# Second feed-forward of a two-layer cross-attention kernel: one normalisation, a transposed down product, group masks, and one block with the attention

## The chip, the cores and the metric

The kernel runs on one core of a Trainium2 chip. The metric is the device time of one execution in microseconds (us), from launch to end; lower is better. The kernel is written by hand for five engines (TensorE, VectorE, ScalarE, GpSimd, called POOL here, and SyncE, called SP), with semaphores between them. Each engine executes its own list of instructions in order.

## The reference

The input x is 32 batches of 128 rows and 128 columns, in f32. Four stages each add to x: cross-attention 0, feed-forward 0 (two of eight experts and a shared one), cross-attention 1, feed-forward 1. The change concerns the last:

```
x = x + _L1_xattn_ref(_layernorm(x), ctx_1024, w_q, w_k, w_v, w_o)
x = x + _L1_ffn_ref(_layernorm(x), Wg, ln_scale, ln_bias, W1, b1, W2, b2)

def _L1_ffn_ref(xt, Wg, ln_scale, ln_bias, W1, b1, W2, b2):   # 8 experts, hidden width 32
    top1 = argmax(xt @ Wg.T)                                  # one expert for each row
    xhat = (xt - mean(xt)) * rsqrt(var(xt) + 1e-5)            # a second normalisation
    for e in range(8):
        h = gelu((xhat * ln_scale[e] + ln_bias[e]) @ W1[e] + b1[e])
        y += (top1 == e) * (h @ W2[e] + b2[e])
    return y
```

The eight hidden layers of 32 are together 256 wide, two blocks of 128. All experts are computed for all rows and a mask keeps one.

## The kernel before

x lies in on-chip memory as one 128 x 128 tile for each batch. `GB` = 4 batches make a group, and there are `G` = 8 groups. `build` runs the constants, `attention(0)`, `ffn0`, `attention(1)` and `ffn1`, each of the four in an `nc.Block` of its own: all engines meet between two of them.

`attention(1)` runs a software pipeline over `t` from -17 to 35. Batch b has its score products and maxima at t = b, its exponentials at t = b + 2, its division at t = b + 3 and its addition to x (`add_x`, L563) at t = b + 4. The negative t fill the pipeline: VectorE adds the gathered rows of feed-forward 0 (`routed`, L500) and takes statistics there, SP issues the copies that build the stacked keys and queries (`stack`, L286).

`ffn1` (L1370) runs one step per group. VectorE takes mean and variance of x (`statistics`, L1480), POOL forms the inverse deviation, VectorE writes the normalised tile `xt` (`norm`, L1490), and the same again on `xt` gives `xh`. TensorE transposes both, 4 + 4 tiles (`transposes`, L1571, by `transpose_in`, L187), ScalarE copies both out (`inputs`, L1440). `logits` (L1579) multiplies the transposed `xt` by the gate, `route` (L1513) finds the largest of eight with four `max` and four `max_index` and writes a mask of 8 columns per tile. Four transposes turn it, ScalarE copies it twice (`masks`, L1455: f32 and bf16), and two bf16 products spread the 8 rows over the 256 hidden ones (L1620). `up` (L1587) makes the hidden layer, ScalarE applies gelu, VectorE multiplies by the spread mask (L1553). The down product (L1628 to L1634) takes, for each of the four tiles, a column block of the masked hidden layer as the stationary operand, so that its result lies like x; VectorE adds it (L1563), SP stores the group.

The order within a step on TensorE is mask transposes, input transposes of the next group, spread, logits and up of the next group, down. `group_steps` (L72) runs the first two steps, a loop over the middle ones, and the last two. The eight weight loads of the stage, and the folding of `ln_scale` into W1 and of `ln_bias` into b1, stand at the beginning of `ffn1`'s own block.

Of the kernel before, what the change touches and what calls it, by code (L numbers as in the profile page):

```python
# [24 lines left out]
P = 128  # L25
B = 32
# [8 lines left out]
E1, H1 = 8, 32  # L35
SLOTS = 3
# [35 lines left out]
def group_steps(eng, step):  # L72

    step(0, 0)
    step(0, 1)
    with eng.Fori(1, G // 2 - 1) as i:
        step(i, 0)
        step(i, 1)
    step(G // 2 - 1, 0)
    step(G // 2 - 1, 1)  # L80


def has_group(i, par, ahead):

    return not isinstance(i, int) or 0 <= 2 * i + par + ahead < G


class Kernel:
# [17 lines left out]

    def wait_apart(self, eng, *counts):


        counts = [(sem, value if isinstance(value, int) else eng.to_reg(value)) for sem, value in counts]  # L110
        eng.wait_ge(self.const_done, CONSTS)
        for sem, value in counts:
            wait(eng, sem, value)
# [4 lines left out]
    def build(self):  # L118
        nc = self.nc
        with self.ctx:  # L120
# [34 lines left out]
            self.ffn1()  # L155
# [39 lines left out]
    def attention(self, l):  # L195
# [20 lines left out]
        with ExitStack() as local:  # L216
# [24 lines left out]
            rest = [sb(f"rest_{n}", [P, GT]) for n in "qk"]  # L241
            w_q, w_qs, w_k, w_ks, w_v, w_o = (self.attn_w[:, n] for n in range(6))
# [22 lines left out]
            with nc.Block() as block:  # L265

                @block.sync
                def _(sp):
# [11 lines left out]
                    load_c(1)  # L280
                    if l == 0:
                        for g in range(1, G):
                            sp.dma_start(self.x[:, bass.ts(g, GB)], self.ins["x"][:, bass.ts(g, GB)],
                                         ).then_inc(x_in[g], 16)
# [25 lines left out]

# [84 lines left out]

# [91 lines left out]


                @block.vector
                def _(dve):  # L490
# [90 lines left out]

                    for t in range(FIRST, B + 4):
# [22 lines left out]
                        if 0 <= t < B:  # L605
                            maxima(t, 2)
                            maxima(t, 3)
                        if t in (-12, -8):
                            head_columns(t // 4 + 4)


                @block.tensor
                def _(pe):
# [89 lines left out]
                    def transpose_u(b):  # L703
                        pe.wait_ge(s["u_out"], b + 1)
                        wait(pe, s["x_add"], b)
# [10 lines left out]
                    for t in range(FIRST, B + 4):  # L716
                        if t < 0:
                            for n in range(WARM):
                                nc.tensor.matmul(ps[:, TAIL_BANK, bass.ts(n % GB, P)], self.ident16[:], self.ident16[:],
                                                 start=True, stop=True)  # L720
                        for w, offset in ((1, K_AT), (0, Q_AT)):
# [37 lines left out]
                        if 0 <= t - 3 < B:  # L759
                            transpose_y(t - 3)  # L760

# [608 lines left out]
    def ffn1(self):  # L1370
        nc, ps = self.nc, self.psum
        s = self.sems("f1", """w_in w_folded fold_mm bias expand stats mv veps rstd xt xstats xmv xveps xrstd xh
            xt_tr xh_tr xtT xhT logit_mm logit top8 idx idxf mask mask_tr maskT mask16 up gelu spread hm down out
            out_dma""")
        XT_BANK, XH_BANK, UP_BANK, SPREAD_BANK, DOWN_BANK, MISC_BANK = 0, 1, 2, 4, 6, 7
        NB1 = E1 * H1 // P
        xt, xh = self.xn, self.hat
        xtT, xhT = self.xT, self.cT

        with ExitStack() as local:  # L1380
            def sb(name, shape, dtype=F32):
                return local.enter_context(nc.sbuf_tensor(f"f1_{name}", shape, dtype))

            w1 = sb("w1", [P, E1, H1])
            w1s = sb("w1s", [P, E1, H1])
            lns = sb("lns", [P, E1])
            lnb = sb("lnb", [P, E1])
            b1 = sb("b1", [P, NB1])
            b1e = sb("b1e", [P, NB1])
            w2 = sb("w2", [P, NB1, P])  # L1390
            b2 = sb("b2", [E1, P])
            wg = sb("wg", [P, E1])
            expand = sb("expand", [E1, NB1 * P])
            expand16 = sb("expand16", [E1, NB1 * P], BF16)
            bn = sb("bn", [P, 2, GB, 6])
            mv = sb("mv", [P, 2, GB, 2])
            veps = sb("veps", [P, 2, GB])
            rstd = sb("rstd", [P, 2, GB])
            logit = sb("logit", [P, GB, E1])
            top8 = sb("top8", [P, GB, E1])  # L1400
            idx = sb("idx", [P, GB, E1], U32)
            idxf = sb("idxf", [P, GB, 1])
            mask = sb("mask", [P, GB, E1])
            maskT = sb("maskT", [E1, GT])
            mask16 = sb("mask16", [E1, GT], BF16)
            hg = sb("hg", [P, 2, NB1, GT])
            hm = sb("hm", [P, NB1, GT])

            def cols(ap, j):
                return ap[:, j * P:(j + 1) * P]  # L1410

            with nc.Block() as block:  # L1412
                @block.sync
                def _(sp):
                    pairs = ((w1, "f1_w1"), (lns, "f1_lns"), (lnb, "f1_lnb"), (b1, "f1_b1"), (w2, "f1_w2"),
                             (b2, "f1_b2"), (wg, "f1_wg"), (expand, "f1_expand"))
                    for dst, name in pairs:
                        sp.dma_start(dst[:], self.ins[name]).then_inc(s["w_in"], 16)
                    with sp.Fori(0, G) as g:
                        sp.wait_ge(s["out"], g + 1)  # L1420
                        sp.dma_start(self.out[:, bass.ts(g, GB)], self.x[:, bass.ts(g, GB)]).then_inc(s["out_dma"], 16)
# [280 lines left out]
```

## Time and profile before

| | us |
|---|---|
| device time, median of 3 runs | 925.22 |
| lowest and highest of the 3 | 920.69, 929.68 |
| the profiled execution | 921.03 |
| its span, first to last instruction | 919.30 |
| TensorE matmul busy in the span | 725.9 (79%) |
| VectorE busy | 569.7 (62%) |
| ScalarE busy | 508.4 (55%) |
| POOL busy | 325.8 (35%) |

The times of stages and steps come from the span; the profiled execution is 1.73 us longer than its span. The profile gives TensorE's granted clock as a share of full speed: 1.00 is 2.4 GHz, 0.50 is 1.2 GHz, and a value between is a mean over a stretch with both. Matmuls are pipelined, so their busy times overlap; distances between starts tell more.

### The profile page before, as it was taken

What the parts mean: (1) busy time and instruction counts of PE and PEld (TensorE: products, weight loads), DVE (VectorE), ACT (ScalarE), POOL (GpSimd) and SP (SyncE); (2) the same over time, 40 slices, a digit from 0 to 9 for tenths busy, and PEclk for the clock granted to TensorE, in tenths of its full rate; (3) what the DMA queues carried; (4) which work ended last, traced back from release to release, by engine and by line L of the source; (5) the groups of instructions that cost most, each with busy time, mean ns of one, the idle gap of its engine ahead of it and who ended that gap; (6) DMA issues with size and microseconds to landing.
All of it is one profiled execution on the core that took longest, in us unless ns stands there. A gap on an engine that the chain in (4) does not pass through costs nothing. (4 is left out here: it accounts for less than half of the span.)

```text
span 919.3 us, 19721 instructions
## 1 busy us (share of the span) xinstructions
PE 725.9 (79%) x6654; PEld 541.7 (59%) x6678; DVE 569.7 (62%) x1521; ACT 508.4 (55%) x811; POOL 325.8 (35%) x507
## 2 busy tenths in 40 slices
PE   5779999994787212799999996464888799957997
PEld 4546666663765101688888885342555576634664
DVE  6788887773884102555555555646888776735882
ACT  4358888883475103655555565123677688832431
POOL 5665454213727772000000002666655421112220
PEclk9999999997588555999999997777999999976997
DMA  4586655611003211211121112467256455000000
GB/s 149 86 149 122 118 104 96 117 32 48 24 19 110 72 51 46 62 56 48 46 70 48 47 48 72 86 103 132 68 89 95 88 70 71 2 14 0 35 23 35
DMA packets 69248, 63.27 MB, mean 69 GB/s; under 512 B 7938, under 2 KB 60452, under 8 KB 69156
## 3 DMA queue, kind: packets, MB, share of 16 engines
q1 hardware_dynamic: 55716, 48.93, 26.9%
q0 software_dynamic: 4096, 8.40, 3.5%
q10 hardware_dynamic: 9344, 4.72, 1.8%
q8 instruction: 57, 0.93, 0.5%
q14 instruction: 35, 0.29, 0.1%
HBM read 21.16 MB, written 15.66 MB: 40 GB/s over the span
## 5 line engine op out<-in xcount | busy, mean ns | idle before, releaser
L559 DVE TENSOR_REDUCE a_negmax<-psum 128x4 f32<-128x512 f32 x256 | 164.5, 685 | 7.0 <-PE psum L663 5.0
L432 ACT ACTIVATE temp<-psum 128x1024 f32<-128x1024 f32 x128 | 131.1, 1024 | 26.9 <-PE psum L674 14.0
L1216 DVE TENSOR_TENSOR f_h_lo<-psum,f_h_hi 128x512 fp32r<-128x512 f32 x71 | 49.1, 692 | 83.1 <-ACT f_h_hi L1024 83.1
L663 PE MATMUL psum<-a_k_stack,a_q_stack 96*128 96x256 bf16 x512 | 82.3, 280 | 14.9 <-DVE a_negmax L559 14.7
L688 PE MATMUL psum<-temp,a_v_st 128*18 128x128 f32 x2048 | 82.9, 280 | 7.3 <-ACT temp L432 3.1
L674 PE MATMUL psum<-a_q_stack,a_k_stack 128*128 128x128 bf16 x1024 | 79.7, 221 | 4.3 <-ACT temp L432 3.0
L674 PEld LDWEIGHTS psum<-a_q_stack,a_k_stack 128*128 128x128 bf16 x1024 | 61.0, 98 | 27.5 <-issue 27.0
L937 POOL DMA_INDIRECT xs<-scratch,slots x64 | 64.3, 1005 | 35.1 <-issue 35.1
L688 PEld LDWEIGHTS psum<-temp,a_v_st 128*18 128x18 f32 x2048 | 47.1, 98 | 49.7 <-issue 40.0
L317 POOL MEMSET a_nm_cols<- 128x256 bf16 x2 | 0.6, 311 | 213.0 <-POOLq L105 213.0
L370 POOL CAST a_nm_cols<-a_negmax 128x16 bf16<-128x16 f32 x64 | 13.5, 211 | 174.1 <-DVE a_negmax L559 173.5
L641 PE MATMUL psum<-scratch,attn_w 128*128 128x512 f32 x96 | 57.1, 679 | 22.6 <-issue 13.4
L327 POOL DMA_INDIRECT a_yg<-ys,slots x64 | 64.8, 1013 | 16.4 <-issue 15.1
L447 ACT ACTIVATE a_q_stack<-psum 32x1024 bf16<-32x1024 bf16 x64 | 65.0, 1016 | 4.1 <-PE psum L696 2.6
L1172 DVE TENSOR_TENSOR f_h_lo<-f_hid,f_h_hi 128x512 fp32r<-128x512 f32 x32 | 21.2, 695 | 71.0 <-remote 50.5
L1017 ACT ACTIVATE f_hid<-psum 128x512 f32<-128x512 f32 x71 | 42.6, 600 | 39.0 <-PE psum L1327 38.9
L663 PEld LDWEIGHTS psum<-a_k_stack,a_q_stack 96*128 96x128 bf16 x512 | 44.6, 100 | 29.0 <-DVE a_negmax L559 19.7
L565 DVE TENSOR_TENSOR x<-psum,x 128x128 f32<-128x128 f32 x64 | 18.6, 290 | 57.8 <-PE psum L700 51.7
L190 PE MATMUL psum<-ident,scratch 128*128 128x128 f32 x192 | 32.2, 301 | 23.9 <-DVE scratch L1496 13.3
L1345 PE MATMUL psum<-f_w,f_h_hi 128*128 x284 | 50.9, 300 | 0.0
L1249 PE MATMUL psum<-f_x_hi,f_ws_hi 128*128 128x512 f32 x32 | 15.8, 495 | 42.4 <-issue 29.2
L1351 PE MATMUL psum<-f_w,f_h_lo 128*128 x284 | 45.6, 283 | 0.0
(220 smaller groups left out, 1784.3 us busy)
## 6 DMA issues: line engine op xcount, KB each, us to landing
a_k_stack<-a_k_parts SPq DMA_DIRECT2D x192, 64.0 KB
a_q_stack<-a_q_parts SPq DMA_DIRECT2D x96, 128.0 KB
xs<-zeros ACTq DMA_DIRECT2D x8, 576.0 KB, 4.5
f_w_in<-in_f_w SPq DMA_DIRECT2D x18, 256.0 KB
scratch<-xs SPq DMA_DIRECT2D x18, 256.0 KB, 3.1
ys<-scratch SPq DMA_DIRECT2D x17, 256.0 KB, 2.4
scratch<-in_ctx SPq DMA_DIRECT2D x16, 256.0 KB, 4.3
x<-in_x SPq DMA_DIRECT2D x8, 256.0 KB, 6.2
```

Of the source, the lines that this page charges most:

```text
L327: pool.indirect_dma_start(yg[:, b % YG, n], None, self.ys[:], bass.IndirectOffsetOnAxis(self.slots[:, b, n:n + 1], 0),).then_inc(gathered[ ...
L432: nc.scalar.activation(pt[:, unit].rearrange("p a b t -> p (a b t)"), ps[:, P2_BANK:P2_BANK + 2].rearrange("p a n -> p (a n)"), ACT.Exp, s ...
L447: nc.scalar.activation(rows, nm_psum[STACK_ROWS:P].unsqueeze(1).to_broadcast([MAX_ROWS, BLK, P]), ACT.Copy).then_inc(s["nm_out"], 1)
L559: nc.vector.tensor_reduce(negmax[:, b % 2, :, 2 * unit:2 * unit + 2].rearrange("p n b -> p b n"), ps[:, P1_BANK + unit % 2].rearrange("p ( ...
L641: nc.tensor.matmul(ps[:, A_BANK], weights[w][swapped], (self.xT, self.cT)[w][:, g % 2], start=True, stop=True).then_inc(s["mm_" + qk[w]], 1)
L663: last = nc.tensor.matmul(ps[:, P1_BANK + unit % 2, 2 * j * P:2 * (j + 1) * P], q_cols(b, blk, STACK_ROWS), k_cols(b, blk, STACK_ROWS, sli ...
L674: last = nc.tensor.matmul(ps[:, P2_BANK + par, bass.ts(j, P)], k_cols(b, blk, P, par), q_cols(b, blk, P), start=True, stop=True)
L688: last = nc.tensor.matmul(ps[32 * j:32 * j + V_COLS, PV_BANK, bass.ts(half, P)], v_st[:, b % 2, c0:c0 + V_COLS], pt[:, half, par, j], star ...
L937: pool.indirect_dma_start(self.xs[:], bass.IndirectOffsetOnAxis(self.slots[:, b, n:n + 1], 0), xn[:, b], None,).then_inc(self.scattered, 16)
L1216: nc.vector.tensor_tensor(h_lo[:, n % 2], ps[:, H_BANKS[n % 2]], h_hi[:, n % 2], ALU.subtract,).then_inc(s["bh_lo"], 1)
L1345: nc.tensor.matmul(bank[:, 0:2 * P], h_hi[:, k % 2, bass.ts(hb, P)], w[:, e, c:c + 2 * P], start=hb == 0, stop=False)
L1351: last = nc.tensor.matmul(bank[:, 0:P], h_lo[:, k % 2, bass.ts(hb, P)], w[:, e, c:c + P], start=False, stop=hb == HB - 1)
```

## The change

`ffn1` is replaced by functions that `attention(1)` calls inside its own block, so nothing separates the two stages but semaphores.

- One normalisation. The variance of the normalised tile follows from the first, so the two are one: POOL forms `(var * (1 + eps) + eps * eps) ** -0.5` and VectorE writes one tile `xh`. The logits use it too. Statistics of the first two groups, and their norms, are placed in the attention's last t on VectorE (t = 32 to 34), those of the third behind its loop.
- The down product is transposed: the stationary operand is W2, the moving one the masked hidden layer of all four tiles, 512 columns. ScalarE copies the result out (`copy_out`), TensorE transposes it back in four tiles (`back`), VectorE adds.
- The bias row b2 is taken as three bf16 parts under one zero row block (32 rows), one bf16 product of 512 columns.
- The mask: maximum, compare with it, times rank, maximum, compare, five operations on all four tiles; the last writes four copies of the 8 columns in bf16. Four bf16 transposes, one copy.
- The loads are issued by SP behind the second context load of the attention; the folding runs at t = 0 on VectorE, TensorE and POOL, and ScalarE issues three small transfers for b2 at t = 4.
- Loops are written out, and TensorE's order in a step is transposes of group t, logits t-1, down t-2, mask transposes t-1, up t-1, back t-2, spread t-1.

The core of the diff:

```diff
             self.attention(1)
-            self.ffn1()
@@ attention, SP: behind load_c(1)
+                    if l == 1:
+                        self.ffn1_load(sp)
@@ attention, VectorE, inside the loop over t
+                        if l == 1 and t == 0:
+                            self.ffn1_weights_dve(dve, TAIL_BANK)
+                        if l == 1 and t >= B:
+                            if t - B < 2:
+                                first_statistics(t - B)
+                            if t - B >= 1 and t - B < 3:
+                                first_norm(t - B - 1)
...
+                    if l == 1:
+                        first_statistics(2)
+                        self.ffn1_dve(dve, s["x_add"], A_BANK, P2_BANK, TAIL_BANK)
@@ POOL, t == 0: ffn1_weights_pool; ScalarE, t == 4: ffn1_weights_act; TensorE, t == 0: ffn1_weights_pe
+    def ffn1_weights_act(self, act):
+        f = self.f1
+        act.wait_ge(f.s["b2_low"], 1)
+        act.wait_ge(f.s["b2_zero"], 1)
+        for part in range(3):
+            act.dma_start(f.b2_rows[E1 * (part + 1):E1 * (part + 2)], f.b2_parts[:, part]).then_inc(f.s["b2_rows"], 16)
@@ ffn1_pool
+            nc.gpsimd.tensor_scalar(f.veps[:, g % 2], f.mv[:, g % 2, :, 1], 1.0 + EPS_LN, EPS_LN * EPS_LN,
+                                    ALU.mult, ALU.add).then_inc(f.s["veps"], 1)
@@ ffn1_act
+        copy_xT(0)
+        for t in range(1, G + 2):
+            if t < G:
+                copy_xT(t)
+            if t >= 2:
+                copy_out(t - 2)
+            if t - 1 < G:
+                copy_mask(t - 1)
+                gelu(t - 1)
@@ ffn1_dve
+        def route(g):
+            dve.wait_ge(f.s["logit_mm"], g + 1)
+            nc.vector.tensor_reduce(f.top[:], logit, AX, ALU.max).then_inc(f.s["top"], 1)
+            dve.wait_ge(f.s["top"], g + 1)
+            nc.vector.tensor_tensor(f.eq[:], logit, f.top[:].unsqueeze(2).to_broadcast([P, GB, E1]), ALU.is_equal,
+                                    ).then_inc(f.s["eq"], 1)
...
+        for t in range(1, G + 2):
+            if t >= 2:
+                gated(t - 2)
+            if t - 1 < G:
+                route(t - 1)
+            if t + 2 < G:
+                statistics(t + 2)
+            if t + 1 < G:
+                norm(t + 1)
+            if t >= 2:
+                add_x(t - 2)
@@ ffn1_pe
+        def down(g):
...
+            nc.tensor.matmul(ps[:, DOWN_BANK], f.b2_rows[:], f.maskT[:], start=True, stop=False)
+            for blk in range(NB1):
+                pe.wait_ge(f.s["hm"], NB1 * g + blk + 1)
+                last = nc.tensor.matmul(ps[:, DOWN_BANK], f.w2[:, blk], f.hm[:, blk], start=False, stop=blk == NB1 - 1)
+            last.then_inc(f.s["down"], 1)
...
+        transposes(0)
+        for t in range(1, G + 2):
+            if t < G:
+                transposes(t)
+            if t - 1 < G:
+                logits(t - 1)
+            if t >= 2:
+                down(t - 2)
+            if t - 1 < G:
+                transpose_mask(t - 1)
+                up(t - 1)
+            if t >= 2:
+                back(t - 2)
+            if t - 1 < G:
+                spread(t - 1)
```

## Rows read from the trace of the kernel before

**Rows 1.** Windows: start:end, length, busy us (instructions) per engine, granted clock, DMA share, GB/s

```profile
566.40:631.40 65.00, 30.43 (x232) 23.57 (x232) 37.12 (x86) 18.05 (x21) 45.65 (x49) 0.71 0.60 108
...
640.00:817.00 177.00, 153.52 (x2049) 104.41 (x2048) 131.47 (x306) 134.55 (x194) 67.36 (x139) 0.97 0.41 66
...
715.50:718.00 2.50, 0.21 (x4) 0.09 (x2) 0.44 (x2) 0.48 (x1) 0.95 (x1) 1.00 0.66 123
718.00:720.00 2.00, 1.72 (x14) 1.25 (x14) 1.55 (x5) 1.95 (x3) 0.00 (x0) 0.74 0.54 112
...
810.00:817.00 7.00, 4.20 (x51) 2.44 (x50) 1.97 (x7) 2.72 (x5) 0.00 (x0) 1.00 0.00 0
...
846.00:850.00 4.00, 4.00 (x26) 3.12 (x25) 1.23 (x5) 0.49 (x1) 0.00 (x0) 1.00 0.00 0
...
859.00:868.00 9.00, 8.64 (x49) 5.81 (x49) 7.83 (x42) 3.39 (x6) 2.52 (x4) 1.00 0.08 29
```

**Rows 2.** Timeline, TensorE, 868 to 880: start, us, line, operation, count, idle before

```profile
868.34 0.60 PE L1612 MATMUL psum<-ident,f_mask 128*8 128x128 f32 x4
868.77 1.04 PE L190 MATMUL psum<-ident,scratch 128*128 128x128 f32 x8
870.17 0.60 PE L1620 MATMUL psum<-f_mask,f_expand 8*128 8x512 bf16 x2 [0.36 <-ACT f_mask L1460]
870.70 1.06 PE L1583 MATMUL psum<-f_wg,scratch 128*128 128x8 f32 x8
871.61 1.96 PE L1591 MATMUL psum<-scratch,f_w1s 128*128 128x512 f32 x4
873.50 0.48 PE L1630 MATMUL psum<-f_b,f_maskT 8*128 8x128 f32 x2
873.92 0.71 PE L1632 MATMUL psum<-f_w,f_hm 128*128 128x128 f32 x4
...
877.63 0.60 PE L1612 MATMUL psum<-ident,f_mask 128*8 128x128 f32 x4
```

**Rows 3.** Timeline, 816 to 832: TensorE, and the copy behind its first transposes

```profile
821.32 1.11 PE L190 MATMUL psum<-ident,scratch 128*128 128x128 f32 x4 [4.80 <-DVE scratch L1496]
...
822.47 0.60 ACT L1443 ACTIVATE scratch<-psum 128x512 f32<-128x512 f32 x1 [6.49 <-PE psum L190]
...
826.80 1.87 PE L1583 MATMUL psum<-f_wg,scratch 128*128 128x8 f32 x8
828.53 3.48 PE L1591 MATMUL psum<-scratch,f_w1s 128*128 128x512 f32 x4
```

**Rows 4.** Timeline, VectorE: the last addition of the attention and of the feed-forward

```profile
816.56 0.29 DVE L565 TENSOR_TENSOR x<-psum,x 128x128 f32<-128x128 f32 x1 [1.27 <-PE psum L700]
...
916.03 0.69 DVE L1563 TENSOR_TENSOR x<-psum,x 128x512 f32<-128x512 f32 x1 [6.91 <-PE psum L1632]
```

**Rows 5.** Groups by line and form, 838 to 906, VectorE: busy us, mean ns, idle before

```profile
L1553 DVE TENSOR_TENSOR f_hm<-f_hg,psum 128x512 f32<-128x512 f32 x14 | 9.0, 684 | 3.9 <-PE psum L1620 3.9
L1496 DVE TENSOR_SCALAR scratch<-scratch,f_mv,f_rstd 128x128 f32<-128x128 f32 x27 | 7.5, 344 | 0.0
L1483 DVE BATCH_NORM_STATS2 f_bn<-scratch 128x6 f32<-128x128 f32 x24 | 5.2, 282 | 0.2
L1487 DVE BATCH_NORM_AGGREGATE f_mv<-f_bn 128x2 f32<-128x6 f32 x48 | 4.6, 157 | 1.1
...
L1563 DVE TENSOR_TENSOR x<-psum,x 128x512 f32 x4 | 2.8, 692 | 2.0 <-PE psum L1632 2.0
...
L1530 DVE TENSOR_TENSOR f_mask<-iota,f_idxf 128x32 f32<-128x32 f32 x7 | 1.3, 192 | 0.2
```

**Rows 6.** Timeline, VectorE: the attention's first maxima; the folding in the feed-forward

```profile
631.37 2.68 DVE L559 TENSOR_REDUCE a_negmax<-psum 128x4 f32<-128x512 f32 x4
...
825.29 1.26 DVE L1536 TENSOR_SCALAR f_w1s<-f_w,f_lns 128x32 f32<-128x32 f32 x8
```

**Rows 7.** Timeline, ScalarE's queue: a DMA issue in the first attention

```profile
99.67 0.37 ACTq L485 DMA_DIRECT2D xs<-zeros  x1
```

## What the change was predicted to do

> **What bounds the kernel now.** I read four views. First the windows, which cut the span into the stages: second attention until about 817 us, second feed-forward from there to the end. The reader is to see that inside the feed-forward TensorE is busy 8.64 of 9.00 us at a granted clock of 1.00 (the 2.4 GHz level), VectorE 7.83, ScalarE 3.39 [rows 1]: in its steady part TensorE is the bound, with VectorE second. Then TensorE's timeline of one step, where the eight groups repeat [rows 2]: from one mask transpose at 868.34 to the next at 877.63 is 9.29 us, and the only wait in it is 0.36 us for the mask copy in front of the spread. Third, the rows at the lower clock level (1.2 GHz) at the beginning of the stage [rows 3], and VectorE's last addition of either stage [rows 4]. That of the second attention starts at 816.56, the program ends at 919.30, so the stage costs 102.5 us; I count from 816.5 as 102.8. At its beginning TensorE idles 4.80 us for the first normalised tile [rows 3] and runs at the lower level; the upper one is back at 846 [rows 1].
>
> **The step, part by part (TensorE).** By start-to-start times in [rows 2]: mask transposes 0.43, eight input transposes 1.40 until the spread with the 0.36 us wait in it (1.04 busy), spread 0.53, logits 0.91, up 1.89, down 4.13 (four pairs of 0.42 + 0.62). Sum 9.29.
> - *Down product.* Removed: four tiles, each two passes with the bias row and four with the hidden halves. Added: one bf16 product with 512 columns for the bias (half a spread, which has two such: 0.27) and two f32 products with 512 columns, the shape of the up product, so 1.89. 2.16 instead of 4.13.
> - *Transposes.* One normalisation leaves four transposes (0.52) instead of eight; four come back for the output (0.52). Nothing gained but the place.
> - *Mask.* Four transposes on bf16 rather than f32: unknown in this shape; at most 0.43 as now, at least half of it. I take 0.3, between them.
> - Logits, up and spread stay: 0.91, 1.89, 0.53 (a 32-row mask instead of an 8-row one; no row separates row counts, and I leave it at 0.53).
>
> New step: 0.52 + 0.91 + 2.16 + 0.3 + 1.89 + 0.52 + 0.53 = 6.83; I use 6.8, with 6.5 and 7.3 as ends.
>
> **Is it covered by the other engines?** VectorE per step by [rows 5]: two gated products 1.37, statistics 4 x 0.28 + 4 x 0.16 = 1.76 at most (the timeline overlaps them to less), normalisation 4 x 0.34 = 1.38, addition 0.69. The new route is five small operations; four have the size of the mask row (0.19), the fifth writes 128 values per partition, for which the nearest row is one of the tile operations (0.28 to 0.34). 4 x 0.19 + 0.3, with four waits on its own results of some 0.05, gives 1.3. Sum 6.5 busy, just under TensorE's 6.8; with the second normalisation gone it was 7.83 plus idle before. The order counts: in a step VectorE does gated(t-2), route(t-1), statistics, norm, then waits for the back transposes. Measured from the start of TensorE's step, gated ends at 1.4 and route at 2.7, while TensorE reaches the mask transposes at 0.52 + 0.91 + 2.16 = 3.6: 0.9 us to spare. The mask copy is then done by 4.8, and the spread comes at 6.3: the wait of 0.36 vanishes, since up and back now lie in between. ScalarE has two gelus and three copies instead of four, so less than its 3.39 us. The output's copy (0.60 by the copy row [rows 3]) lies under the up product. The back transposes end near 6.3, add_x takes 0.69, so gated(t-1) begins at 7.0, 0.2 us after TensorE's next step began; the down product waits for it only 1.43 us into that step, so it still fits.
>
> **Fill.** Statistics and norm of the first two groups move into the last steps of the attention, where VectorE waits 1.27 us in front of its last addition [rows 4]. I cost them at 0.3 us there (the norm of one group slightly overruns one such gap); without the gaps they would cost two times 1.76 + 1.38, 6.3. So the 4.80 us wait in front of the first transpose goes, and the second round of statistics and norm with it. What is left is a chain: transposes, copy 0.60, transposes, logits, route 1.3, mask transposes, copy, up, spread. At the lower level by [rows 3]: 1.11 + 0.60 + 1.11 + 1.87 + 1.3 + 0.6 + 3.48 + 1.0 (twice 0.53) = 11.1. At the upper level: 0.52 + 0.60 + 0.52 + 0.91 + 1.3 + 0.3 + 1.89 + 0.53 = 6.6, plus hops of 0.1, some 7.5. The clock is at 1.00 until 817 [rows 1] and fell there in a 4.80 us idle stretch; it also stood at 0.74 behind the pause of 715.5 to 718 with 0.21 us of work [rows 1]. The new chain has idle pieces of at most 1.5 us. I take 10, nearer the low level.
>
> **Steps and end.** Seven steps at 6.8 are 47.6. If the clock is low when they start, as it now is until shortly before 846 [rows 1], the first costs up to 6.4 more (a step at the low level is 1.11 + 1.87 + 4.0 + 0.6 + 3.48 + 1.11 + 1.0 = 13.2); I take 2.5. The end: gated 1.4, last half of down 0.9 to 1.7, copy 0.6, back 0.5 to 1.1, addition 0.69, and from the addition's end (916.03 + 0.69 = 916.72) to 919.30 the store, 2.6 [rows 4]: 7 to 8.3, I take 8.
> Sum 10 + 47.6 + 2.5 + 8 = 68.1 against 102.8: 34.7 us saved; between 62 (all warm) and 77 (7.3 per step, all low).
>
> **What is added to the attention.** *VectorE* at its first tile: the folding of w1 (1.26 [rows 6]) and five small operations at 0.2 to 0.3, 2.6 us, behind the four maxima at 631.37 [rows 6]. TensorE's next score products and the next maxima queue behind it. That stage has VectorE at 131 of 177 us [rows 1], so there is room to catch up; between 0 and 2.6, I take 1.5. *SP* issues eight loads behind the second context load, in front of a load that has to wait for TensorE anyway: hidden. They move 0.28 MB (by their shapes, two of 128 KB and six small ones) into a stretch that runs 108 GB/s at a DMA share of 0.60 [rows 1]: if all of it stood in the way, 2.6 us; if none, 0. I take 0.2, as the share is far from full. The Trainium skill (DMA: Bandwidth & Descriptors, Issuing engines are not separate DMA queues) says that transfers started by different engines run on the same 16 DMA engines and interleave. By that rule alone the gathers that POOL issues there would be held up by these loads, the sum would be 2.4 us longer. *ScalarE* issues three small transfers, 0.37 each [rows 7], 1.1 us once; its 134.55 of 177 us leave room, 0 to 1.1, I take 0, with that room as cover. *POOL* gets five small operations of the same size as VectorE's, 1 us, with 67 of 177 us busy: 0. With the 0.3 at the end: 2.0, ends 0 and 7.
>
> **Sum.** 921.03 (the profiled execution, span 919.30) - 34.7 + 2.0 = 888.3. The median before, 925.22, is 4.2 above that execution; by it the same difference gives 892.5. I forecast **888**.
>
> **Rivals.**
> - *A, the forecast:* TensorE sets a step of 6.5 to 7.3. 0.76.
> - *B, VectorE becomes the bound.* The sums are close (6.5 against 6.8). If the small operations cost 0.4 each with their waits, VectorE's step is 7.5, and since the next gated product stands behind the addition, which stands behind the back transposes, some of TensorE's time adds: 8.0. 7 x 1.2 = 8.4 more, 897. For it: VectorE runs in order and has two waits on TensorE per step. Against: the spare 0.9 us and 1.2 us above. 0.10.
> - *C, the preparation costs the attention its full bound*, 7 to 9 instead of 2: 895. For it: the attention's beginning is a chain of gathers and VectorE. Against: it is paid once, and later steps have slack. 0.08.
> - *D, slower: the clock stays low.* If TensorE stayed at 1.2 GHz for all seven steps: 11.1 + 7 x 13.2 + 8.3 = 111.8, 9.0 more than before, with the 2.0 932. It decides from the fifth low step on (32.7 / 6.4). For it: the chain that fills the pipeline is full of short waits and its rows are at the low level now [rows 3]. Against: before, with waits of the same kind, the level came back within a step of unbroken work (1.00 from 846 on [rows 1]). 0.02. The Trainium skill (Perfetto Trace Analysis, Matmul Optimizations) says that the matrix engine scales with its utilisation, so that products should run back to back in batches. By that rule a busier step keeps the high level, which the steady rows bear out.
> - *E:* several low steps and C together, 916 to 925, no measurable change. 0.04.
>
> **Chances and range.** Within 1% is about what a measurement of this kernel can tell from no change. Faster by over 1%: A, B, C, 0.94; same 0.04; slower 0.02. Range 878 to 901: below, all warm with nothing lost (921 - 41 = 880, with a little for a faster step); above, B or C by the median's base (897 + 4.2). That leaves out about 2 in 10.
>
> **What the profile would show.** The first transposes of the feed-forward within 1 us of the attention's last product; a period of 6.5 to 7.3 between mask transposes; no wait before the spread; the w2 product as four passes of 512 columns in about 1.9 us; at most 2 us of shift in the attention's end (817 now). Wrong if the period is 8 with TensorE waiting for VectorE (B), if the attention ends after 821 (C), or if the granted clock stays near 0.5 after the first step (D).

## Result and profile after

The changed kernel takes 886.28 us (median of 10 runs, 881.38 to 892.59), the kernel before 924.35 beside it (10 runs). The ratio is 0.962, with a 95% interval of 0.957 to 0.967: faster. Ratios and their intervals leave out executions that took over 1.5% longer than the fastest of the same kernel, so they are not the quotients of the medians. Forecast were 888 and a range of 878 to 901.

The profiled execution took 885.25 us, its span 883.5. Windows of the span (columns as in [rows 1]), which answer to those of before:

```profile
818.00:824.00 6.00, 4.16 (x18) 3.70 (x18) 2.30 (x15) 1.19 (x2) 1.20 (x2) 0.50 0.01 3
824.00:828.46 4.46, 4.16 (x10) 1.63 (x11) 2.41 (x13) 2.04 (x3) 1.20 (x2) 0.64 0.00 2
...
835.50:842.35 6.85, 6.85 (x33) 3.64 (x32) 5.13 (x21) 3.04 (x5) 1.21 (x2) 1.00 0.10 38
```

In a steady step (the last row) TensorE is busy all the time at a granted clock of 1.00, VectorE 5.13 of 6.85 us, where the kernel before had 8.64 and 7.83 of 9.00 [rows 1]. The clock falls to 0.50 at the seam of the two stages, from about 817 on, and is back at 1.00 shortly after 827; before, it was back between 845 and 846.

TensorE's timeline: the attention's last product, the fill, and one steady step, which answers to [rows 2].

```profile
817.92 0.80 PE L702 MATMUL psum<-attn_w,a_yT 128*128 128x128 f32 x2 [0.37 <-ACT a_yT L441]
818.51 1.06 PE L170 MATMUL psum<-ident,a_f_xh 128*128 128x128 f32 x4
820.35 1.09 PE L170 MATMUL psum<-ident,a_f_xh 128*128 128x128 f32 x4 [0.78 <-ACT a_f_xT L1487]
821.23 1.72 PE L1612 MATMUL psum<-a_f_wg,a_f_xT 128*128 128x8 f32 x8
824.30 0.61 PE L1628 MATMUL psum<-ident,a_f_mask 128*32 128x128 bf16 x4 [1.36 <-DVE a_f_mask L1563]
824.84 3.16 PE L1622 MATMUL psum<-a_f_xT,a_f_w1s 128*128 128x512 f32 x4
...
828.46 0.66 PE L170 MATMUL psum<-ident,a_f_xh 128*128 128x128 f32 x4
...
839.14 0.40 PE L1628 MATMUL psum<-ident,a_f_mask 128*32 128x128 bf16 x4
839.46 1.99 PE L1622 MATMUL psum<-a_f_xT,a_f_w1s 128*128 128x512 f32 x4
841.28 0.60 PE L170 MATMUL psum<-ident,a_f_outT 128*128 128x128 f32 x4
841.82 0.60 PE L1639 MATMUL psum<-a_f_maskT,a_f_expand_rows 32*128 32x512 bf16 x2
842.35 0.66 PE L170 MATMUL psum<-ident,a_f_xh 128*128 128x128 f32 x4
842.84 0.96 PE L1612 MATMUL psum<-a_f_wg,a_f_xT 128*128 128x8 f32 x8
843.73 0.39 PE L1650 MATMUL psum<-a_f_maskT,a_f_b_rows 32*128 32x512 bf16 x1
844.05 1.98 PE L1653 MATMUL psum<-a_f_hm,a_f_w 128*128 128x512 f32 x4
845.96 0.40 PE L1628 MATMUL psum<-ident,a_f_mask 128*32 128x128 bf16 x4
```

The first transposes stand right behind the attention's last product (818.51), where the kernel before waited 4.80 us [rows 3]. From mask transposes to mask transposes it is 6.82 us, and the timeline lists no wait in front of the spread. VectorE's last addition of the attention ends at 819.04, so the new stage takes 64.46 us to the end of the span, the old one 102.45 (816.85 to 919.30). Divided at the mask transposes (the first at 831.84 before, the second at 849.82, the eighth at 905.44; now 824.30, 832.32 and 872.86) the difference falls into four parts:

| part of the stage | before | after | saved |
|---|---|---|---|
| last addition to first mask transposes | 14.99 | 5.26 | 9.73 |
| first to second mask transposes | 17.98 | 8.02 | 9.96 |
| second to eighth, six steps | 55.62 | 40.54 | 15.08 |
| eighth to the end | 13.86 | 10.64 | 3.22 |
| sum | 102.45 | 64.46 | 37.99 |

Half of the gain is in the fill and the first step, not in the steady steps. Of the first step's 9.96 some 3 are its shorter work (9.29 against 6.82 - 0.53, as the first step has no transposes back); the rest is waiting and the lower clock level.

What was put into the attention, on VectorE and ScalarE:

```profile
632.15 2.68 DVE L550 TENSOR_REDUCE a_negmax<-psum 128x4 f32<-128x512 f32 x4
...
634.88 1.28 DVE L1443 TENSOR_SCALAR a_f_w1s<-a_f_w,a_f_lns 128x32 f32<-128x32 f32 x8
...
638.61 2.68 DVE L550 TENSOR_REDUCE a_negmax<-psum 128x4 f32<-128x512 f32 x4
```

```profile
659.29 2.55 ACTq L1468 DMA_DIRECT2D a_f_b_rows<-a_f_b_parts  x3
661.95 0.60 ACT L408 ACTIVATE a_k_parts<-psum 128x512 bf16<-128x512 f32 x1 [2.44 <-issue]
```

From the first maxima to the second it is 6.46 us (before: 631.37 to 636.30, 4.93), because VectorE's preparation stands between. The three transfers for b2 hold ScalarE's queue for 2.55 us. At the seventh maxima the attention is 3.65 us behind before (38.68 against 35.03 from the first), at its end 1.4 (186.89 against 185.48). From the attention's start to its last addition it took 250.31, before 250.48. The two profiled executions lie 35.8 us apart: 38.0 saved in the stage, 0.2 in the attention, and 2.36 lost because the attention starts later in this one, behind work that the change doesn't touch.

### The profile page after: what moved, and what is told of

It reads as the page before. It is cut to its first block and busy times, and to the rows that moved or that the text cites. A ratio compares the mean times of both kernels' runs of the same rounds, so it can differ in the third digit from the quotient of the medians.

```text
span 883.5 us, 19033 instructions
## 1 busy us (share of the span) xinstructions
PE 706.6 (80%) x6502; PEld 521.3 (59%) x6526; DVE 545.8 (62%) x1349; ACT 505.7 (57%) x802; POOL 318.4 (36%) x495
## 5 line engine op out<-in xcount | busy, mean ns | idle before, releaser
L643 PE MATMUL psum<-scratch,attn_w 128*128 128x512 f32 x96 | 59.6, 706 | 19.0 <-issue 6.4
L312 POOL DMA_INDIRECT a_yg<-ys,slots x64 | 65.9, 1029 | 16.3 <-issue 15.3
L435 ACT ACTIVATE a_q_stack<-psum 32x1024 bf16<-32x1024 bf16 x64 | 65.1, 1017 | 4.7 <-PE psum L698 3.1
L1025 ACT ACTIVATE f_hid<-psum 128x512 f32<-128x512 f32 x71 | 42.6, 600 | 40.3 <-PE psum L1335 40.1
L976 ACT ACTIVATE f_h_hi<-f_hid 128x512 fp32r<-128x512 f32 x32 | 19.6, 627 | 55.3 <-issue 30.5
L1017 ACT ACTIVATE f_x_hi<-psum,f_nw 128x128 fp32r<-128x128 f32 x71 | 26.1, 369 | 34.1 <-PE psum L1323 34.1
```

The source lines that it names most:

```text
L312: pool.indirect_dma_start(yg[:, b % YG, n], None, self.ys[:], bass.IndirectOffsetOnAxis(self.slots[:, b, n:n + 1], 0),).then_inc(gathered[ ...
L435: nc.scalar.activation(rows, nm_psum[STACK_ROWS:P].unsqueeze(1).to_broadcast([MAX_ROWS, BLK, P]), ACT.Copy).then_inc(s["nm_out"], 1)
L643: nc.tensor.matmul(ps[:, A_BANK], weights[w][swapped], (self.xT, self.cT)[w][:, g % 2], start=True, stop=True).then_inc(s["mm_" + qk[w]], 1)
```

## Experiments

Each run changes the kernel after. Attention lengths scatter by several us from run to run where nothing in them differs (first maxima to last addition 183.8 to 189.7), so I read the stage from the attention's last addition to the end of the span, in the profiled execution of each run; its undisturbed steps repeat to 0.02 us. The after kernel has 64.46 there.

| run | stage, us | device time, us (runs) | ratio to before, 95% |
|---|---|---|---|
| down in four tiles, bf16 bias | 79.79 | 902.38 (4) | 0.966 to 0.990 |
| down in four tiles, f32 bias | 107.08 | 927.60 (10) | 0.998 to 1.009 |
| statistics and norm twice | 65.62 | 890.1 (2) | 0.957 to 0.978 |
| old route | 69.29 | 887.81 (2) | 0.956 to 0.974 |
| two blocks | 73.52 | 889.04 (4) | 0.963 to 0.975 |
| f32 tiles, up first | 104.63 | 930.91 (4) | 1.007 to 1.019 |
| bf16 tiles, up first | 85.32 | 900.48 (4) | 0.970 to 0.984 |
| a wait before down | 81.11 | 888.59 and 902.90 (2) | not taken |
| f32 tiles, wait filled | 90.77 | 909.88 (10) | 0.982 to 0.991 |
| a wait before down, filled | 76.96 | 896.18 (2) | 0.961 to 0.985 |
| filled waits, early preparation | 61.25 | 880.44 (4) | 0.949 to 0.965 |
| the same, both tables early | 61.29 | 877.62 (6) | 0.945 to 0.955 |

### The down product, undone in two ways

```diff
-            nc.tensor.matmul(ps[:, DOWN_BANK], f.b2_rows[:], f.maskT[:], start=True, stop=False)
...
+            pe.wait_ge(f.s["hm"], NB1 * (g + 1))
+            for j in range(GB):
+                out = ps[:, DOWN_BANK, bass.ts(j, P)]
+                nc.tensor.matmul(out, f.maskT[:, bass.ts(j, P)], f.b2_rows[:], start=True, stop=False)
+                for blk in range(NB1):
+                    last = nc.tensor.matmul(out, f.hm[:, blk, bass.ts(j, P)], f.w2[:, blk], start=False,
+                                            stop=blk == NB1 - 1)
...
+                nc.tensor.matmul(out, f.mask32[:, bass.ts(j, P)], f.b2[:], start=True, stop=False)
```

`copy_out` and `back` are gone. The last line is the second run's bias: `f.b2` and an f32 copy of the mask by ScalarE.

> Undoes the transposition of the down product alone: four tiles, each one bf16 product with the 32-row bias and two f32 products of 128 columns, no copy out, no back transposes, the addition reads the down bank. Theory of the record's sum, with the change's own rows: what made the old down product dear was its two f32 passes for the bias (0.42 a tile, 1.68 a step); with the bf16 bias the four tiles cost about 4 x (0.1 + 0.62) = 2.9, the present down and back 2.29 + 0.54 = 2.8, so the period stays at 6.9 to 7.1 (now 6.82), and the end gets shorter by a copy and four transposes (1.3); device time within 2 us of the changed kernel. Rival: the transposition itself saves the 1.97 of the old step (4.13 to 2.16), less the 0.52 for the way back: then the period is 8.2 to 8.3 and the time 9 to 10 us longer.

> As the kernel before it (down product in four tiles), and the bias taken as one f32 row block again (8 rows, with an f32 copy of the mask by ScalarE), so the old down product inside the new order. If the bias is the dear part: down 4.13, period 0.52 + 0.91 + 4.13 + 0.33 + 1.82 + 0.53 = 8.2 to 8.3, eight steps give about 9 to 11 us more than with the bf16 bias. Rival: the period stays near that of the bf16 bias (within 0.3), because the dear part of the old down product was the tiles.

Both expectations fell. TensorE's timeline with the f32 bias, the third step between mask transposes and the beginning of the fourth:

```profile
855.86 0.96 PE L1617 MATMUL psum<-a_f_wg,a_f_xT 128*128 128x8 f32 x8
857.10 0.46 PE L1661 MATMUL psum<-a_f_b,a_f_mask 8*128 8x128 f32 x2 [0.28 <-DVE a_f_hm L1576]
857.49 0.71 PE L1663 MATMUL psum<-a_f_w,a_f_hm 128*128 128x128 f32 x4
858.13 0.62 PE L1661 MATMUL psum<-a_f_b,a_f_mask 8*128 8x128 f32 x2
858.67 1.22 PE L1663 MATMUL psum<-a_f_w,a_f_hm 128*128 128x128 f32 x4
859.82 0.79 PE L1661 MATMUL psum<-a_f_b,a_f_mask 8*128 8x128 f32 x2
...
864.11 3.78 PE L1627 MATMUL psum<-a_f_xT,a_f_w1s 128*128 128x512 f32 x4
...
869.21 0.96 PE L1617 MATMUL psum<-a_f_wg,a_f_xT 128*128 128x8 f32 x8
870.25 0.46 PE L1661 MATMUL psum<-a_f_b,a_f_mask 8*128 8x128 f32 x2
870.63 0.71 PE L1663 MATMUL psum<-a_f_w,a_f_hm 128*128 128x128 f32 x4
...
872.59 0.79 PE L1661 MATMUL psum<-a_f_b,a_f_mask 8*128 8x128 f32 x2
```

The first tile runs at the upper level (0.46 and 0.71 us), the third at the lower (0.79), and the up product takes 3.78 instead of 1.98. The clock falls 1 to 1.5 us behind a wait of 0.28 us that stands in front of down. It falls in down in each of the first four steps, which take 12.8 to 13.8 us, in the first three behind waits of 0.66, 0.33 and 0.28 us. In the fourth it falls too, at 872, though the timeline lists no wait there: from the start of the logits to that of down it is 1.04 us, against 0.89 from the logits to the bias product in the steady step of the changed kernel. With the bf16 bias it falls once among the later steps. The undisturbed ones take 7.74, not 7.0: 3.18 for the four tiles, and a wait of 0.33, since the gelu of that step is no longer covered by the transposes back. So undoing the down product alone, bias and all, gives back the whole gain, and more of it through the clock than through its own length. I had not priced that at all.

### Normalisation twice, old route, two blocks

The three edits, in this order; the last puts all engines' parts of the feed-forward, and the first statistics and norms, into a block behind the attention's.

```diff
+            for j in range(GB):
+                last = nc.vector.bn_stats(f.bn2[:, g % 2, j], self.x[:, GB * g + j])
...
-            nc.vector.tensor_reduce(f.top[:], logit, AX, ALU.max).then_inc(f.s["top"], 1)
+            nc.vector.tensor_copy(f.logit[:], logit).then_inc(f.s["top"], 1)
+            for j in range(GB):
+                last = nc.vector.max(f.top8[:, j], f.logit[:, j])
...
+            if l == 1:
+                with nc.Block() as block:
```

> Adds VectorE work only: every statistics and norm of the feed-forward is issued twice, the second into buffers that nobody reads (0.86 + 0.38 + 1.08 = 2.3 us for each group; the output is unchanged). VectorE has 5.1 of 6.82 us busy per step. Theory: it would become the bound at 7.4 busy plus its waits for TensorE, so a period of 7.6 to 8.3 in the steps that still normalise a group, 5 to 9 us in all; the second normalisation would have kept much of the old step. Rival: VectorE's 1.5 us wait for the back transposes and the slack in front of the mask take it, period below 7.1.

The rival came closer: 7.02 a step, VectorE without a pause, 1.2 us in the stage. Summed busy times had given 7.4, but the rows overlap. VectorE is the bound in this run, by a hair: in the new order VectorE's work for a second normalisation costs 0.2 us a step. What its chain through POOL and its four more transposes would add, no run shows.

> Undoes the five small operations alone: copy of the logits, four max, four max_index, cast, compare (the four copies of the mask stay). By the old kernel's rows that is about 0.8 us longer on VectorE between the logits and the mask; the mask transposes now come 0.67 us behind the mask. Theory: period 6.8 to 7.0, and about 0.8 us more in the fill, 1 to 3 us in all. Rival: the route is on the chain of every step, period 7.6, 7 us in all.

The steps are unchanged, 6.82. Of the 0.8 us, 0.6 show in the fill (first mask transposes 5.87 us behind the last addition instead of 5.26). The stage is 4.8 longer, since the low level lasted longer and the first step took 12.0 us instead of 8.0. That can't be put down to the old route: the low level at the seam lasted 10 us in the changed kernel (817 to 827) and in the run with a wait before down, but 20 in the run with that wait filled (both below), whose instructions are the same for the first 15 of them. The spare 0.67 us of the expectation are those of the last step; in the steady ones it is 0.94.

> Undoes the overlap alone: the feed-forward's steps stand in a block of their own behind the attention, so the engines meet first, and the first statistics and norms come behind that meeting (weights and folding stay inside the attention). Theory of the record: the 4.8 us idle of the kernel before comes back, less one of two normalisations: 3 to 5 us from the last addition to the first transposes and a longer low phase, 5 to 9 us in all, 891 to 895; steps unchanged at 6.82. Rival: the fill is bound by its own chain of copies and route, and the norms under the attention's end save under 2 us.

```profile
813.14 1.12 PE L170 MATMUL psum<-ident,a_f_xh 128*128 128x128 f32 x4 [4.58 <-DVE a_f_xh L1547]
```

The wait of the kernel before comes back, as the theory has it: 4.58 us in front of the first transposes, and the first mask transposes 10.1 us behind the last addition, 4.9 later. The steps are 6.82. The stage is 9.1 us longer, but 4.0 of that lie in the first step (12.0 instead of 8.0 at the lower level) and are open to the same doubt as in the old route. The device times show 3 us, and the four executions lie 9 us apart.

### Is it the order, the tiles, or the wait?

```diff
             if t - 1 < G:
                 logits(t - 1)
+                up(t - 1)
             if t >= 2:
                 down(t - 2)
             if t - 1 < G:
                 transpose_mask(t - 1)
-                up(t - 1)
```

> The run with the down product in four tiles and f32 bias (927.6) lost the whole gain, and its granted clock fell to 0.50 in each of its first steps about 1 us after down began, behind eight narrow logit products and a 0.33 us wait. Here the same instructions, and TensorE's order alone is changed: up stands between logits and down, as in the kernel before. Theory (order): narrow logit products, the wait and short tile products in one row let the clock fall; with up between them it stays at 1.00, period 0.49 + 0.90 + 1.9 + 4.15 + 0.33 + 0.53 = 8.3, device time about 896 to 899. Rival (the tiles alone): the many 128-column products of down themselves let it fall, wherever they stand: period again 12 to 13 in most steps, 918 or more.

> The down product in four tiles with the bf16 bias (902.4), again with up between logits and down. Theory (order): no low phase after the fill, no wait for the hidden layer, period 0.49 + 0.90 + 1.9 + 3.18 + 0.33 + 0.53 = 7.3 instead of 7.74; device time 888 to 891, so that the transposition by itself is worth 0.5 us a step. Rival (tiles alone): low phases remain, 895 or more.

The theory of order fell: 104.63 us, steps of 9.0 to 14.5. But the edit had moved the wait, not removed it. Now the mask's copy has no cover and TensorE waits 0.68 us in front of the spread; the clock falls in the logits or the up product behind it. With the bf16 bias the undisturbed steps take 8.0, and others 9.2 to 9.7 (its profiled execution was the slowest of the four and is read for this pattern alone). So these two runs don't acquit the tiles, but they bring the wait under suspicion: it has moved, and the fall with it.

```diff
             if t - 1 < G:
                 spread(t - 1)
+            if t >= 2:
+                back(t - 2)
...
+            pe.wait_ge(f.s["hm"], NB1 * (g + 1))
             nc.tensor.matmul(ps[:, DOWN_BANK], f.b2_rows[:], f.maskT[:], start=True, stop=False)
```

> The changed kernel with its transposed down product and the same instructions, but the transposes back stand behind the spread and the bias product waits for the whole masked hidden layer, so that TensorE waits about 0.6 us behind the logits in every step. Theory (order, dense products behind the wait): the clock stays at 1.00, period 7.4 to 7.5, 890 to 893. Rival (the wait is what lets the clock fall): granted clock near 0.5 behind the wait in several steps, period 9 or more in them, 898 or more.

```profile
844.29 0.37 PE L1651 MATMUL psum<-a_f_maskT,a_f_b_rows 32*128 32x512 bf16 x1 [0.84 <-DVE a_f_hm L1572]
844.59 1.98 PE L1654 MATMUL psum<-a_f_hm,a_f_w 128*128 128x512 f32 x4
846.51 0.40 PE L1628 MATMUL psum<-ident,a_f_mask 128*32 128x128 bf16 x4
...
852.00 0.45 PE L1651 MATMUL psum<-a_f_maskT,a_f_b_rows 32*128 32x512 bf16 x1 [0.84 <-DVE a_f_hm L1572]
852.39 3.55 PE L1654 MATMUL psum<-a_f_hm,a_f_w 128*128 128x512 f32 x4
855.87 0.40 PE L1628 MATMUL psum<-ident,a_f_mask 128*32 128x128 bf16 x4
```

Here down is the transposed product of 512-column passes, and still the clock falls behind a wait of 0.84 us, in every second step: w2 takes 1.98 us in one step, 3.55 in the next, and the steps alternate between 7.71 and 9.36. So it takes no tiles for that, and the rival of the expectation holds. If it is the wait, it must help to fill it (15 products here, 7 in the f32 tiles):

```diff
+            for i in range(15):
+                nc.tensor.matmul(ps[:, DOWN_BANK, bass.ts(i % GB, P)], self.ident16[:], self.ident16[:],
+                                 start=True, stop=True)
             pe.wait_ge(f.s["hm"], NB1 * (g + 1))
```

> The run with a 0.84 us wait in front of the transposed down product (stage 81.1 us; its steps alternate between 7.7 and 9.4 us, the clock falling in every second one), and TensorE computes fifteen dummy bf16 products of 128 columns in that wait. Theory W: the clock stays at 1.00 and every step takes 7.7 us, stage 71 to 74 us. Rival (the order of spread and back is what lets it fall, not the wait): the steps alternate as before, stage 80 or more.

```profile
851.90 0.96 PE L1612 MATMUL psum<-a_f_wg,a_f_xT 128*128 128x8 f32 x8
852.72 1.00 PE L1651 MATMUL psum<-ident 128*128 128x128 bf16 x15
853.64 0.38 PE L1654 MATMUL psum<-a_f_maskT,a_f_b_rows 32*128 32x512 bf16 x1
853.96 1.98 PE L1657 MATMUL psum<-a_f_hm,a_f_w 128*128 128x512 f32 x4
855.87 0.40 PE L1628 MATMUL psum<-ident,a_f_mask 128*32 128x128 bf16 x4
```

All six steps now take 7.64 to 7.69, at 1.00. The stage is at 77.0, above the 71 to 74 expected, because its fill, whose waits are not filled, ran at the lower level (first step 13.4). The device times of two executions each (888.59 and 902.90 unfilled, 900.63 and 891.74 filled) can't show the difference.

> The run with the down product in four tiles and f32 bias (927.6), and in its 0.33 us wait in front of down TensorE computes seven dummy bf16 products of 128 columns into the bank that down overwrites. Theory W (a short wait in each step is what lets the granted clock fall, 1 to 2 us behind it): the clock stays at 1.00 after the fill, mask transposes follow each other in 8.6 to 8.8 us (now 9.0 to 13.8), and the stage from the attention's last addition to the end shrinks from 107.1 to 78 to 84 us. Rival (the many short products of down themselves): the clock falls in most steps as before, stage 100 or more.

```profile
889.97 1.06 PE L1617 MATMUL psum<-a_f_wg,a_f_xT 128*128 128x8 f32 x8
890.88 0.55 PE L1659 MATMUL psum<-ident 128*128 128x128 bf16 x7
891.66 0.48 PE L1664 MATMUL psum<-a_f_b,a_f_mask 8*128 8x128 f32 x2 [0.23 <-DVE a_f_hm L1576]
892.07 0.71 PE L1666 MATMUL psum<-a_f_w,a_f_hm 128*128 128x128 f32 x4
892.72 0.60 PE L1664 MATMUL psum<-a_f_b,a_f_mask 8*128 8x128 f32 x2
893.25 1.22 PE L1666 MATMUL psum<-a_f_w,a_f_hm 128*128 128x128 f32 x4
```

Four steps in a row take 8.78 to 8.79, where the same instructions without the dummies took 9.9 to 13.0. The clock falls three times behind down's start, each time 0.5 to 2 us behind a wait that the seven dummies left open: 0.27 us at 834.44, 0.23 at 891.66, as shown, and 0.88 at 904.75. Because of these and the fill the stage is at 90.8, not below 84; 16.3 less than unfilled, with more instructions. Without a wait, the tiles of 128 columns held the upper level in four steps out of four. So in both arrangements the falls go with the wait, with order and tiles unchanged: the wait is shown to take part in them. It is not the whole cause, as many steps have such a wait and no fall, and the fourth step of the f32 tiles a fall without a listed wait.

### Filling the start

`warm` is called with 7, 10 and 5 in the attention's last steps, with 11 and 20 in the fill. The last line is the second run's alone, at t = 0.

```diff
+                    def warm(n):
+                        pe.wait_ge(s["negmax"], 4 * B)
+                        for i in range(n):
+                            nc.tensor.matmul(ps[:, P1_BANK, bass.ts(i % GB, P)], self.ident16[:], self.ident16[:],
+                                             start=True, stop=True)
...
+                        if l == 1 and t == -2:
+                            self.ffn1_weights_early(dve)
...
+                        if l == 1 and t == B + 2:
+                            nc.scalar.activation(self.f1.dummy[:], self.zero[:], ACT.Gelu, bias=self.f1.b1e[:, 0:1],
...
+                            nc.scalar.activation(self.f1.dummy2[:], self.zero[:], ACT.Exp, scale=SCALE,
```

> The changed kernel with three edits at its two ends, to be read apart in the trace. (1) Dummy bf16 products fill TensorE's waits in the attention's last steps and in the fill (7 to 20 at five places). (2) VectorE's part of the weight preparation stands two steps earlier, where it waits 4.3 us for gathered rows, and ScalarE's three transfers at t = 0, where it is idle for 10.8 us. (3) ScalarE loads the gelu table while it waits at the attention's end. Theory of clock: the clock stays at 1.00 through the fill; first to second mask transposes 6.9 to 7.3 us (now 8.02), the last addition to the first mask transposes 4 to 4.6 (now 5.26), stage 61 to 62.5 (now 64.46). Theory of preparation: the attention from its start to its last addition gets 2 to 4 us shorter than 250.3, if the preparation's 2.1 us on VectorE and 2.5 us of transfers count in full; if later waits absorb them, as the record has it, it stays within 1 us. Device time 879 to 885.

```profile
...
816.00:820.00 4.00, 3.75 (x46) 3.55 (x46) 2.41 (x14) 1.27 (x3) 1.20 (x2) 1.00 0.00 0
820.00:824.00 4.00, 3.78 (x23) 1.84 (x21) 2.90 (x16) 1.96 (x3) 1.20 (x2) 1.00 0.00 2
824.00:828.00 4.00, 4.00 (x20) 2.17 (x19) 3.83 (x19) 1.49 (x3) 0.49 (x2) 1.00 0.00 0
```

The clock stays at 1.00 across the seam. The first mask transposes come 3.66 us behind the last addition (after: 5.26), and the first step takes 6.39 (8.02; it has no transposes back yet). Both are below what was expected; the stage takes 61.25. From the first maxima to the second it is 4.93 again, as before the change, to the seventh 34.67 (after: 38.68), to the last addition 182.0, less than in any of the eleven runs with the preparation in the old place. But the expectation counted from the attention's start, and from there it is 247.4 (after: 250.3), with two of the eleven at 246.2 and 247.4, too: start to first maxima takes 65.4 here, 62.0 to 65.1 in the eleven. That the earlier preparation shortens the attention as a whole is not shown.

> The version with the filled waits, the early preparation and the early gelu table (880.4), and ScalarE also loads its table for the exponentials ahead, at t = 0 where it idles 10.9 us (a dummy exponential of one column), instead of in front of the first exponential of the second attention, where TensorE then waits 1.9 us. Theory (the filled, early parts hold): stage from the last addition to the end 61 to 62 us with the clock at 1.00; first to second group of maxima 4.93 us, first to seventh 34.7 as in the version before or down to 33.4 if the table load was on the chain; device time 877 to 882, the ratio to the kernel before 0.950 to 0.958, below the changed kernel's 0.957 to 0.967. Rival: the 880.4 was scatter of four executions, the median comes back to 884 or more; and the table load is absorbed by later waits, no change at the seventh maxima.

```profile
645.48 0.61 PE L684 MATMUL psum<-a_q_stack,a_k_stack 128*128 128x128 bf16 x8 [0.34 <-ACT temp L420]
```

From the first to the seventh maxima it is 33.81, and the wait in front of the second score products is 0.34 us instead of 1.91: there the table load (1.28 us) was on the chain. By the last addition nothing is left of it (182.0 from the first maxima in both runs), as the rival had it, and the stage stays at 61.29. The device time is 877.62 us, the ratio 0.950 (0.945 to 0.955). This interval lies below that of the changed kernel, so this version beats both, but it overlaps that of the version without the early exponential table (0.949 to 0.965): what the early load gives is not shown.

## Why the prediction came out right, and where it didn't

- **The bound and the step.** TensorE sets the step, 6.82 us against 6.83 from the sum. Its terms by start-to-start: transposes 0.49, logits 0.89, down 0.31 + 1.92 (forecast: 2.16), mask transposes 0.33, up 1.82, back 0.53, spread 0.53. The wait in front of the spread is gone, as forecast.
- **VectorE.** The forecast 6.5 us busy is 5.13. The row means count overlapping parts twice: statistics took 1.24 instead of 1.76, the norm 1.08 instead of 1.38. The spare time in front of the mask transposes is 0.94 in the steady steps (forecast: 0.9). Rival B was further off than 0.10 says: with 2.3 us of work added to VectorE a step is only 0.2 longer.
- **Fill, steps, end.** It is 9.7 us from the last addition's start to the third group's transposes (forecast: 10), 47.5 for seven steps (47.6), 7.5 for the end (8). The 2.5 us for a first step at the lower level were not paid, as the upper level is back shortly after 827. That is the luck of this execution: in the run with the filled wait, with the same fill, the level was back 20 us behind its fall, and the first step took 13.4. In all 38.0 are saved instead of 34.7: this sum is the larger miss. That the total came within 3 us of the profiled execution is also luck: the stage came out 3.3 better than forecast and the attention 2.2, while the attention's start lay 2.4 later.
- **Attention.** VectorE's 1.5 us is what the second maxima show (1.53). ScalarE's issues were mis-sized: 0.85 each, not 0.37 as in the first attention [rows 7], 2.55 in all, and not all under cover. The delay is 2.5 us at the fifth maxima, ahead of them, and 3.8 at the sixth, behind them. Most of it is absorbed later; the attention's length is within 0.2 of before, so the forecast 2.0 was too much for this execution. The eight loads on SP cost nothing seen: attention start to first maxima took 63.4 us, 65.0 before. The rule that I weighed there (the Trainium skill, DMA: Bandwidth & Descriptors, Issuing engines are not separate DMA queues) would have added 2.4. As that stretch took 62.0 to 65.1 in the eleven runs that have it as the changed kernel has it, a cost of that size is neither shown nor excluded.
- **The step that failed** is the one that costs the down product and the clock as two things. I priced the old one at 1.97 us a step against the new, 1.45 with the way back of 0.52, and put the clock into a rival of 0.02 that had to last for seven steps. The length was right: at the upper level the transposition with its way back is worth 0.42 (3.18 to 2.76) and the bf16 bias 1.04 (4.22 to 3.18), 1.46 together. But without them the new order has a wait in most steps, the clock falls in down, and 42.6 us are gone. In the steady steps of the shipped order the timeline lists no wait and the clock stays at 1.00; that so much hangs on this stood nowhere in my forecast. The gains of the parts don't add up to 38.0: undone one at a time they cost 15.3 or 42.6, 9.1, 4.8 and, for VectorE's share of a second normalisation, 1.2. Of the first four, 4.0 to 5.7 each lie in a first step at the lower level, which is partly chance.
- *Open:* why the kernel before kept the upper level in six steps with a wait of 0.36 us in each [rows 2], and the bf16 tiles in most of theirs with 0.33, while the f32 tiles lost it in three steps behind 0.28 to 0.33, kept it in one behind 0.33, and lost it in one behind no listed wait. All falls within the steps of the filled f32 run stood behind a wait, but not every wait has a fall behind it. Nor was the early preparation run apart from the filled waits and the early gelu table, so their shares are open.

The Trainium skill bears on this in two places. TensorE: Matmul & The Clock Gate (A second HAM failure mode: psum-queue depth-cycling) says of another kernel that an engine which idles briefly and often between groups of matmuls swings between its two levels. The runs with waits of 0.23 to 0.88 us in their steps show such swings here, while the kernel before, with 0.36 us in each of six steps, shows none. ScalarE: Activation LUTs (What ACT_TABLE_LOAD costs) gives about 1283 ns for a load; the rows here show 1.28 us.

## What to carry to other kernels

When TensorE is the bound, look at the clock and at each small wait within the repeating step before pricing its instructions: a reordering that leaves no wait can be worth more than the instructions it removes. Where a wait can't be avoided, dummy products in it can keep the clock up, within the step and at a stage's seam, at some 0.06 us each here (15 between 852.72 and 853.64). Undo the parts of a change singly before crediting them; and where whole runs scatter by 1%, compare a stage or two repeated events of the same run. Even a stage wants more than one execution where the clock's level differs.

## What the hardware showed that I had not expected

- A granted clock fell from 1.00 to 0.50 within 0.2 to 2 us behind a wait of 0.23 to 0.88 us, with TensorE busy nearly all the rest of the step. With 512-column passes it did so too, and there behind every second of such waits only.
- The low level at the seam lasted 10 us in two runs and 20 in a third, whose instructions were the same for the first 15.
- The same instructions with 7 or 15 dummy products more per step were faster: stage 107.1 to 90.8 and 81.1 to 77.0.
- An issue of a small transfer on ScalarE's queue took 0.85 us here, 0.37 in the first attention.
